# Reordered last convolution unit and a second tile transposed on TensorE, in a fused long-convolution and gated-FFN kernel

**Trace summary.** One profiled execution on the slowest core, in us unless ns is written; L12 is line 12 of the kernel. 1 busy time (PEld: TensorE's weight loads), 2 busy tenths in 40 slices (PEclk: granted clock), 3 DMA queues, 4 the chain that ended last, 5 costly groups with the idle time before them and its releaser, 6 DMA issues.

```text
span 757.8 us, 16074 instructions
## 1 busy us (share of the span) xinstructions
PE 732.5 (97%) x5936; PEld 547.3 (72%) x5936; DVE 552.1 (73%) x1083; ACT 488.0 (64%) x962; POOL 421.3 (56%) x483
## 2 busy tenths in 40 slices
PE   6999999999999999999999999799999999999995
PEld 5878878888788888888888888555665556655663
DVE  4898778777788888888888888766656566565644
ACT  3445554444378888788877665456677776777753
POOL 3445554445244443444444434798788878888653
PEclk9999999999999999999999999999999999999998
DMA  8659668999899998999899996622435435442322
GB/s 301 214 177 337 241 216 283 317 319 309 278 277 263 256 267 245 260 258 262 250 247 270 304 264 212 225 57 57 108 88 123 101 89 108 95 128 57 64 55 78
DMA packets 193676, 152.69 MB, mean 202 GB/s; under 512 B 35776, under 2 KB 177216, under 8 KB 193344
## 3 DMA queue, kind: packets, MB, share of 16 engines
q1 hardware_dynamic: 191744, 146.36, 66.6%
q10 hardware_dynamic: 1856, 5.31, 2.1%
HBM read 109.45 MB, written 34.34 MB: 190 GB/s over the span
## 4 chain that ended last, share of the span: by engine, by line
PE 88%; DVE 4%; DMA 3%; ACT 2%; issue 2%; POOL 1%; SPq 0%; POOLq 0%; DVEq 0%; ACTq 0%
PE bank L398 22%; PE bank L472 21%; PE bank L452 19%; PE bank L493 10%; PE bank L411 7%; PE bank L432 3%; PE bank L433 3%; PE bank L434 3%; DMA toep<-filter_rows 1%; DMA wi<-in_WDT 1%; DVE y L857 1%; PE bank L509 1%; DVE wfx L844 1%; DVE prod L832 1%; DMA xt<-in_XT 1%
## 5 line engine op out<-in xcount | busy, mean ns | idle before, releaser
L1033 POOL TENSOR_TENSOR y<-y,gate 128x512 f32<-128x512 f32 (+1 forms) x108 | 124.4, 1157 | 170.2 <-DVE y L857 157.6
L398 PE MATMUL bank<-wps,xs 128*128 128x512 f32 x768 | 183.5, 398 | 7.8 <-DVE wps L790 6.6
L452 PE MATMUL bank<-prod,ei 128*128 128x256 f32 x720 | 188.0, 384 | 1.5 <-DVE y L857 1.5
L398 PEld LDWEIGHTS bank<-wps,xs 128*128 128x128 f32 x768 | 144.7, 190 | 39.4 <-POOL xs L1060 7.3
L832 DVE TENSOR_TENSOR prod<-bank,wfx 128x512 f32<-128x512 f32 x180 | 124.2, 690 | 43.7 <-PE bank L411 43.7
L1060 POOL TENSOR_TENSOR xs<-xt,xs 128x256 fp32r<-128x256 f32 x128 | 93.5, 742 | 101.2 <-ACT xs L607 101.2
L472 PE MATMUL bank<-xh,wq 128*128 128x512 f16 x384 | 145.7, 379 | 0.3 <-DVE hf L905 0.2
L472 PE MATMUL bank<-xl,wq 128*128 128x512 f16 x384 | 145.8, 380 | 0.0
L1052 POOL TENSOR_TENSOR hl<-hf,hh 128x512 f16<-128x512 f32 x95 | 110.7, 1168 | 53.1 <-ACT hh L671 53.1
L452 PEld LDWEIGHTS bank<-prod,ei 128*128 128x128 f32 x720 | 123.6, 192 | 15.7 <-DVE y L857 4.3
L636 ACT ACTIVATE y<-bank,iscl 128x512 f32<-128x512 f32 x96 | 66.0, 687 | 88.0 <-PE bank L434 87.8
(11 more groups left out here) (81 smaller groups left out, 1219.7 us busy)
## 6 DMA issues: line engine op xcount, KB each, us to landing
toep<-filter_rows SPq DMA_DIRECT2D x43, 1024.0 KB, 7.8
gate<-gates SPq DMA_DIRECT2D x48, 512.0 KB, 3.9
xt<-in_XT SPq DMA_DIRECT2D x31, 512.0 KB, 5.2
gates<-st SPq DMA_DIRECT2D x24, 512.0 KB, 4.1
gates<-toep SPq DMA_DIRECT2D x24, 512.0 KB, 4.0
xr<-in_X SPq DMA_DIRECT2D x16, 512.0 KB, 4.7
out_x<-oo SPq DMA_DIRECT2D x15, 512.0 KB, 3.2
toep<-filter_rows SPq DMA_DIRECT2D x10, 512.0 KB, 6.0
```

Source lines behind the costliest of these rows:

```text
L398: mm = pe.matmul(b_proj[n % PBK][:, :], xs[:, n % XSS, hx, k, :], wps[:, hw, k, p * 512:(p + 1) * 512], start=(k == 0 and q == 0), stop=(k ...
L452: mm = pe.matmul(b_out[m % 2][:, half * W:(half + 1) * W], ei[:, h, e0 * P:(e0 + 1) * P], prod[:, n % 3, h, :], start=(h == 0), stop=(h == 1))
L1033: nc.gpsimd.tensor_tensor(y[:, u % NG, a:a + count, :], y[:, u % NG, a:a + count, :], gate[:, a:a + count, :], ALU.mult).then_inc(gated, 1)
```

**Timings so far.**

| | before |
|---|---|
| median of 3 runs | 761.45 us (758.97 to 761.66) |
| profiled execution, own time | 759.56 us |
| profiled execution, span | 757.8 us |
| TensorE matmul busy | 732.5 us (97%) |
| VectorE busy | 552.1 us (73%) |
| ScalarE busy | 488.0 us (64%) |
| GpSimd busy | 421.3 us (56%) |
| product, L832, mean of 180 | 690 ns |
| granted TensorE clock, mean | 0.994 |

**Computes.**

```python
# X is (4, 2048, 256); three stages; filters from a sine encoding
xp = (X @ Wp + bp).reshape(B, T, 4, D)
f  = (pos @ Wf + bf).reshape(T, 3, D)
y = xp[:, :, 0]
for i in range(3):                                   # causal convolution along T, then a gate
    y = causal_conv(y, f[:, i]) * xp[:, :, i + 1]    # written with rfft/irfft of length 2T
x = layernorm(X + y)
g, u = x @ (w_gate / 127).T, x @ (w_up / 127).T      # int32 weights, hidden width 768
x = layernorm(x + (silu(g) * u) @ (w_down / 127).T)
```

**Patch.**

- VectorE: in all units from the second on, the two gathers left over from the unit before come at steps 0 and 1 behind the product of that step (before: steps 1 and 3 behind it, and in the last unit at steps 0 and 1 ahead of it). In the last unit the other gathers also come behind the product. The first low part of unit 1 is computed inside the projection stage.
- The row statistics of tile 0 are split in two pairs of blocks at steps 4 and 6, with the means at step 8. Those of tile 1 move from step 10 to step 15.
- GpSimd: the leftover gate products come at steps 0 and 1, the first gate product of a unit at step 2; the root for tile 0 at step 8, the additions of tiles 1 and 2 at steps 9 and 13, the root for tile 1 behind the last unit.
- ScalarE: casts 0 to 3 stay at steps 1 to 4, casts 4 and 5 (the down weights) follow the split of tile 0 at step 11. Tile 0 is normalised at step 9, tile 1 inside the first FFN tile.
- TensorE: the transposes of tile 0 move from step 10 to step 11; those of tile 1 are new on TensorE, behind group 3 of the first FFN tile, and its DMA transposes are gone.

```diff
@@ -242,7 +242,7 @@
...
         def turns(k):
-            return 16 * ((k + 1) // 2)
+            return 16 * (k // 2)
 
@@ -348,7 +348,7 @@
...
                     for src, dst, ready, done in ((xhn, xh, xhn_ready, xh_in), (xln, xl, xln_ready, xl_in)):
-                        sp.wait_ge(ready, k)
+                        sp.wait_ge(ready, k - 1)
                         sp.dma_start_transpose(dst[:, k % 2].rearrange("p b t n -> p (b t) n"),
@@ -366,8 +366,6 @@
...
                 for k in range(3):
-                    if k == 2:
-                        turn(1)
                     sp.wait_ge(x1_ready, k + 1)
@@ -447,23 +445,27 @@
...
                         pe.wait_ge(z_done, m - 1)
+                    if half == 0 and m < 2:
+                        pe.wait_ge(proj_used, 2 * NT - 1 + m)
                     pe.wait_ge(mult_done, n + 1)
...
 
-                def transposes():
-                    pe.wait_ge(x1n_ready, NB)
+                def transposes(k):
+                    pe.wait_ge(x1n_ready, k * NB + NB)
+                    if k:
+                        pe.wait_ge(xl_ready, KT)
                     for t in range(KT):
                         for b in range(NB):
-                            mm = pe.transpose(b_t[t][:, b * P:(b + 1) * P], x1n[:, 0, b, t * P:(t + 1) * P], ident[:])
+                            mm = pe.transpose(b_t[t][:, b * P:(b + 1) * P], x1n[:, k, b, t * P:(t + 1) * P], ident[:])
                         mm.then_inc(tr_done, 1)
...
                 def ffn_up(k, m, wt, dst):
-                    if k == 0:
-                        pe.wait_ge(xh_ready, KT)
-                        pe.wait_ge(xl_ready, KT)
+                    if k < 2:
+                        pe.wait_ge(xh_ready, k * KT + KT)
+                        pe.wait_ge(xl_ready, k * KT + KT)
                     else:
@@ -560,10 +562,10 @@
...
                             norm(u + 2)
-                        if k == 10 and u == NU - 1:
+                        if k == 11 and u == NU - 1:
                             pe.wait_ge(id_in, 16)
                             pe.wait_ge(toep_out, NU * NQ)
-                            transposes()
+                            transposes(0)
                         if u < NU and k < NE and k != 1 and (u or k >= 3):
@@ -571,7 +573,7 @@
...
                         if k == 14 and u == NU - 1:
-                            pe.wait_ge(w_cast, 6)
+                            pe.wait_ge(w_cast, 4)
                             pe.wait_ge(norm_sum, NU)
@@ -586,10 +588,13 @@
...
                             up_part(k, m)
+                        if m == 3 and k == 0:
+                            transposes(1)
                         if m == 2:
...
                                     pe.wait_ge(z_done, NU * NPAIR)
+                                    pe.wait_ge(w_cast, 6)
                                 down(k - 1)
@@ -648,15 +653,15 @@
...
 
-                def split_first():
-                    act.wait_ge(tr_done, KT)
+                def split_first(k):
                     for t in range(KT):
-                        nc.scalar.activation(xh[:, 0, :, t, :], b_t[t][:, :].rearrange("p (b n) -> p b n", b=NB), ACT.Copy,
+                        act.wait_ge(tr_done, k * KT + t + 1)
+                        nc.scalar.activation(xh[:, k, :, t, :], b_t[t][:, :].rearrange("p (b n) -> p b n", b=NB), ACT.Copy,
                                              scale=XS).then_inc(xh_ready, 1)
...
                     act.wait_ge(x1n_ready, k * NB + NB)
-                    if k >= 3:
+                    if k >= 4:
                         act.wait_ge(xh_in[k % 2], turns(k - 2))
@@ -748,24 +753,27 @@
...
                                 nc.scalar.activation(warm[:], ones[:, 0:1], ACT.Silu)
-                            if 1 <= k <= 6:
+                            if 1 <= k <= 4:
                                 cast(k - 1)
-                            if k == 8:
+                            if k == 9:
                                 norm1(0, range(NB))
-                            if k == 10:
-                                split_first()
-                            if k == 13:
-                                norm1(1, range(NB))
-                                split_x(1)
+                            if k == 11:
+                                split_first(0)
+                                cast(4)
+                                cast(5)
                 for k in range(NA):
...
                     high_h(k, 0)
+                    if k == 0:
+                        norm1(1, range(NB))
                     silu(k, 2)
...
                     high_h(k, 2)
+                    if k == 0:
+                        split_first(1)
                     if k >= 2:
@@ -871,6 +879,9 @@
...
                     last.then_inc(stats, 1)
+                    row_means(slot, count)
+
+                def row_means(slot, count):
                     dve.wait_ge(stats, count)
@@ -879,20 +890,25 @@
...
 
+                def first_pair(h):
+                    for b in (2 * h, 2 * h + 1):
+                        last = nc.vector.bn_stats(bst[:, 0, b, :], x1[:, 0, b, :])
+                    if h:
+                        last.then_inc(stats, 1)
+
                 def stats1(k, count):
...
 
-                def low_first():
-                    for t in range(KT):
-                        dve.wait_ge(xh_ready, t + 1)
-                        nc.vector.scalar_tensor_tensor(
-                            out=xl[:, 0, :, t, :], in0=b_t[t][:, :].rearrange("p (b n) -> p b n", b=NB), scalar=XS,
-                            in1=xh[:, 0, :, t, :], op0=ALU.mult, op1=ALU.subtract).then_inc(xl_ready, 1)
+                def low_first(k, t):
+                    dve.wait_ge(xh_ready, k * KT + t + 1)
+                    nc.vector.scalar_tensor_tensor(
+                        out=xl[:, k, :, t, :], in0=b_t[t][:, :].rearrange("p (b n) -> p b n", b=NB), scalar=XS,
+                        in1=xh[:, k, :, t, :], op0=ALU.mult, op1=ALU.subtract).then_inc(xl_ready, 1)
 
                 def low_x(k):
-                    dve.wait_ge(xhn_ready, k)
-                    if k >= 3:
+                    dve.wait_ge(xhn_ready, k - 1)
+                    if k >= 4:
                         dve.wait_ge(xl_in[k % 2], turns(k - 2))
@@ -963,37 +979,51 @@
...
                         multiply(0, (n - 57) // 2)
+                    if n == 61:
+                        low(1, 0)
                 dve.wait_ge(x_lo, 2 * NT)
...
                     for k in range(NA):
-                        if u >= NU - 1 and k <= 1:
-                            gather(u - 1, NPAIR - 2 + k)
-                        if k >= 5 and k % 2 and u < NU:
+                        if k >= 5 and k % 2 and u < NU - 1:
                             gather(u, (k - 5) // 2)
-                        if k % 2 == 0 and u + 1 < NU:
+                        if k % 2 == 0 and u + 1 < NU and u + k:
                             low(u + 1, k // 2)
...
                             multiply(u, k)
-                        if k in (1, 3) and 1 <= u < NU - 1:
-                            gather(u - 1, NPAIR - 2 + k // 2)
+                        if k <= 1 and u >= 1:
+                            gather(u - 1, NPAIR - 2 + k)
                         if k == 3 and u + 2 < NU:
...
                         if u == NU - 1:
-                            if k in (5, 10):
-                                stats1(k // 5 - 1, k // 5)
-                            if k == 12:
-                                low_first()
+                            if k >= 5 and k % 2:
+                                gather(u, (k - 5) // 2)
+                            if k == 4:
+                                dve.wait_ge(x1_ready, 1)
+                                first_pair(0)
+                            if k == 6:
+                                first_pair(1)
+                            if k == 8:
+                                row_means(0, 1)
+                            if k in (12, 14):
+                                low_first(0, k // 2 - 6)
+                            if k == 15:
+                                stats1(1, 2)
                 for k in range(NA):
                     product(k, 0)
-                    if k + 1 < NA:
+                    if 1 <= k < NA - 1:
                         low_x(k + 1)
                     product(k, 1)
+                    if k == 0:
+                        dve.wait_ge(mean_ready, 2)
                     if k + 2 < NA:
...
                         sum2(k - 1)
+                    if k == 0:
+                        for t in range(KT):
+                            low_first(1, t)
                     product(k, 3)
@@ -1061,22 +1091,22 @@
...
                     for k in range(NA):
-                        if u >= NU - 1 and k <= 1:
+                        if k <= 1 and u >= 1:
                             apply(u - 1, NPAIR - 1 + k)
```

(14 more changed lines are left out.)

**Forecast.** The prediction took TensorE, busy 97% of the span, to bound the kernel. Its terms -4.3 + 1.06 + 0.3 gave -2.9 us, with a tenth or two from earlier units -3.1 us: 758.3 us, range 755.6 to 761.6 us.

**After the run.** The kernel needs nearly the same time, 0.34% less.

The changed kernel took 758.12 us (median of 10 runs, 757.10 to 759.62) against 761.01 us for the kernel before in the same sessions (10 runs, 758.97 to 763.05). The ratio is 0.9966, with a 95% interval of 0.9955 to 0.9977: 0.34% faster. The profiled execution spans 756.5 us, before 757.8 us. The forecast was 758.3 us. Its total came out right, and its parts did not.

The account below looks back on a forecast made before the run.

Parts of the forecast that it names:

- a few tenths: Units before the last: the most they would gain from the change, in us.
- Step 1 of the prediction: Units before the last: TensorE, busy 97% of the span, has almost no gap there, so they gain little.
- Step 2: Last unit: of 5.65 us of TensorE gaps, 1.3 us stay and 4.3 us are saved.
- Step 3: Second tile, last unit's end onward: TensorE transposes cost 1.06 us (first term), new waits 0.3 us (second).

**Why the total was right and its parts were not.**

**Main cause.** The kernel gained where I had put "a few tenths": in the ten units between the first and the last. With the two left-over gathers on VectorE moved from steps 1 and 3 of these units to steps 0 and 1, the gate products on GpSimd moved with them, and nothing else changed, the kernel took 754.23 us against 760.40 us (ratio 0.9924, 0.9910 to 0.9939). With everything else changed and these left in the old place it took 760.82 us against 760.40 us (1.0007, 0.9996 to 1.0018). The new order in the middle units is the whole gain. With the rest of the change added to it, the gain is smaller: the whole change measured 758.12 us against 761.01 us (0.9966, 0.9955 to 0.9977).

**Why they gain.** In this kernel TensorE must wait for VectorE's product of a step before it can start the next state matmul. Before, steps 1 and 3 had a gather of 0.74 or 0.47 us in front of other work (a low part of 0.68 us, at step 3 the scale factors too) and the next product, while at step 0 VectorE had time to spare. In the new order the product of step 2 follows that of step 1 after 1.60 us and not 1.86, and that of step 4 follows that of step 3 after 1.72 us and not 2.11. The state matmul of step 5 then starts 7.26 us behind that of step 0 and not 7.91 us, and a unit takes 24.06 us and not 24.72. No run moved the gathers without GpSimd's gate products. But VectorE shows no wait in these four stretches, so what shortens them is what stands in its own queue, and that is the gathers.

**Step 1 of the prediction, that the earlier units have almost no gap: wrong.** I took it from TensorE's matmul busy time. In units 1 to 10 before, that is 245.02 of 246.96 us, which leaves 1.94 us. Yet with less DMA traffic the same matmuls took 240.61 us in the new order. Matmuls overlap in the trace: a state matmul has 0.27 us and the next starts 0.11 us later, so a short wait is covered by the tail of the matmul ahead. The weight loads show it. They are busy 205.28 us of 246.96 before and 205.68 of 240.61 in that run: the same work in less time, 83% and then 85% of the stretch. The Trainium skill, "Perfetto Trace Analysis", section "Identifying the Most-Contended Engine", says that matmul busy time is no good measure of how close TensorE is to its limit, and that the share of peak and the busy share of weight loads should be read in its place. The two traces agree: weight loads leave 17 and 15% of the stretches free, where matmul busy time left 1.94 of 246.96 us.

**Step 2, that 4.3 of 5.65 us of gaps in the last unit would go: wrong.** From its first state matmul to the first up matmul the last unit takes 27.31 us against 27.87, a gain of 0.56 us. TensorE's idle time there fell from 5.64 to 4.04 us and not by 4.3 us, and the same 128 matmuls were busy for 1.04 us longer. Two things were left out. First, a product that comes ahead of a gather makes the gather late: TensorE's readouts now wait for it five times (0.8 us in all, none before), and the next state matmul comes after 1.62 us in three of these steps, while an undisturbed step takes 1.29 us. Second, the normalised rows come later. ScalarE no longer waits for the down weights, but the statistics, which wait 1.23 us for GpSimd's addition and are dealt out over steps 4 to 8, give the means 13.43 us into the unit and not 9.38 us. GpSimd's root, one gate product behind, adds 0.4 us: gate product until 483.09 us, root until 484.66, normalisation until 486.77, transposes at 486.91. The transposes begin 17.67 us into the unit; before it was 15.20 us, at a place one step earlier in TensorE's queue. I had counted VectorE's load by step, and not when its results were needed.

**Step 3, that the second tile on TensorE costs 1.06 us and 0.3 us of new waits: right in its first term, too low in the second.** The first FFN tile and the start of the second take 16.10 us and not 13.56, so 2.54 us more. The eight transposes are 1.06 us of it. The other 1.5 us are waits: the normalisation (2.07 us) and the split (1.06 us) of the second tile stand in ScalarE's queue in front of silus that TensorE needs. The trace names two of them outright, 0.19 us for the normalised rows and 0.58 us for a silu; the rest shows only as late starts of groups that otherwise follow at 0.86 us. With the second tile transposed by DMA and normalised in the last unit, this stretch took 13.55 us again. The total of that run, 759.36 us, says nothing on this: GpSimd's addition for the second tile stood ahead of the root for the first, and its last unit took 31.31 us and not 27.31. My sum for last unit and FFN together was -2.9 us; the traces of the kernel before and the changed one give +1.98 us.

**What the prediction left out: DMA.** The ten middle units could have given 6.4 us. In the trace of the changed kernel they gave 3.29 us. The difference went to waits for filter rows, which the kernel before did not have: the DMA share there is 0.94. When three quarters of the gate loads of units 1 to 10 were left out (and ScalarE's squares written to a free bank), the share fell to 0.71, the waits in these units were gone, and they took 240.61 us; the same edit in the kernel before left them at 246.99 us. TensorE sped up to where DMA comes next. Unit 0 shows the same: the changed kernel is ahead by 1.43 us at one point of it, waits 1.30 us for filter rows until 214.60 us, and begins unit 1 at 225.57 us, the kernel before at 225.53. Most of that lead is not the change's: TensorE's clock had fallen in the trace of the kernel before, and the kernel with only the middle units changed, with the same instructions up to there and a full clock, is 0.30 us behind the changed one at that point.

**How the errors met.** By the traces: -3.29 us in the middle units, -0.56 in the last, +2.54 in the first FFN tile, together -1.3 us for these two executions, and -2.9 us by the medians (the profiled execution of the kernel before took 759.56 us, less than its median of 761.01). The forecast had about -0.15, -4.3 and +1.36, together -3.1 us. A right total from three wrong terms is luck.

**What stays open.** The middle units alone took 754.23 us, with the first low part of unit 1 hoisted into the projection 755.67 us. Their intervals overlap (0.9910 to 0.9939 and 0.9928 to 0.9958), so it isn't settled whether the earlier start of unit 1's Toeplitz part brings more waits for filter rows later. The traces lean that way: units 1 to 10 took 243.02 to 243.67 us in three kernels with the new middle units and the hoisted part, and 241.50 us in the one trace without it. How much each of ScalarE's and GpSimd's queues adds to the 1.5 us in the first FFN tile was not measured apart.

**What to carry to other kernels.**

When TensorE's matmuls are short and overlap, don't read its gaps from matmul busy time. Measure the distance between the same instruction of two successive units, and compare it with the distance in steps that nothing disturbs; a gap of half a microsecond that repeats ten times is worth more than a visible hole of two. Before work is moved to make room on one engine, note when each moved result is needed: statistics dealt out over several steps take less room in each of them, but their last part comes late. Follow the queues of the other engines too, and ask what transfer comes next once the units run faster.

**What the runs showed of the hardware.**

TensorE's granted clock fell to half, 1.2 of 2.4 GHz, for a few microseconds behind some short idle stretches and not behind others. The columns are the stretch and its length, busy time of TensorE's matmuls, its weight loads, VectorE, ScalarE and GpSimd, then the granted clock, the DMA share and GB/s. The kernel before, from 200 to 206 us, behind 1.72 us of idle time:

```profile
200.00:202.00 2.00, 0.28 (x9) 0.27 (x9) 1.58 (x2) 0.24 (x1) 0.00 (x0) 1.00 0.02 6
202.00:204.00 2.00, 2.00 (x27) 1.82 (x24) 0.69 (x1) 1.91 (x4) 0.00 (x0) 0.63 1.02 389
204.00:206.00 2.00, 2.00 (x19) 1.51 (x18) 0.00 (x0) 1.19 (x2) 0.00 (x0) 0.52 0.96 262
```

The changed kernel has a longer idle stretch, 2.10 us until 203.84 us, and its clock stayed at full:

```profile
202.00:204.00 2.00, 0.16 (x6) 0.19 (x7) 0.69 (x1) 1.65 (x4) 0.00 (x0) 1.00 0.87 344
204.00:206.00 2.00, 2.00 (x34) 1.76 (x31) 1.21 (x6) 1.16 (x3) 0.00 (x0) 1.00 0.98 264
```

The kernel with only the middle units changed is the same as the one before up to this place, and in its trace the clock stayed at full. So whether the clock falls here differs between executions of the same instructions. In the eight traces of this case it fell at this place in four. In these two it cost nothing: without the fall TensorE waited for filter rows in unit 0, 0.19 and 0.59 us, with it not at all, and unit 1 began at 225.52 us without the fall and at 225.53 us with it.
